# Wide-head attention: TensorE's program written out for all 64 tiles in place of a loop

### What is the reference?

```python
x = x + _L0_attn_ref(_layernorm(x), ...)
x = x + _L0_xattn_ref(_layernorm(x), ctx_1024, ctx_1024, mask, ...)
x = x + _L0_ffn_ref(_layernorm(x), ...)
x = x + _L1_attn_ref(_layernorm(x), L1_attn_Wq, L1_attn_Wk, L1_attn_Wv, L1_attn_Wo, L1_attn_bo)
x = x + _L1_xattn_ref(_layernorm(x), ctx_1024, ...)
x = x + _L1_ffn_ref(_layernorm(x), ...)

def _L1_attn_ref(x, Wq, Wk, Wv, Wo, bo):
    q = split_heads(x @ Wq)
    k = split_heads(x @ Wk)
    v = split_heads(x @ Wv)
    q = apply_rope(q)
    k = apply_rope(k)
    sim = jnp.einsum('bid,bjd->bij', q, k) * scale
    sim = jnp.where(causal[None], sim, -jnp.inf)
    attn = jax.nn.softmax(sim, axis=-1)
    out = jnp.einsum('bij,bjd->bid', attn, v)
    return out @ Wo + bo
```

### What was edited?

TensorE's program in the wide-head stage no longer goes through `pipeline`: Python calls the step 69 times, so all 64 tiles and the 5 steps behind them are written out and every count that TensorE waits for is a constant. Buffers, stages, their order in a step, and the programs of the other engines are unchanged.

```diff
@@ -1586,7 +1586,8 @@
                     if has(i - behind, NT):
                         stage(i, i - behind, (u - behind) % 4)
 
-            pipeline(pe, NT, step, LAST, 4, 8)
+            for i in range(NT + LAST):
+                step(i, i % 4)
 
         @block.scalar
         def _(act):
```

### Where does the old version spend its time?

One profiled execution on the slowest core, in us unless ns is written; L12 is line 12 of the kernel. 1 busy time (PEld: TensorE's weight loads), 2 busy tenths in 40 slices (PEclk: granted clock), 3 DMA queues, 4 the chain that ended last, 5 costly groups with the idle time before them and its releaser, 6 DMA issues. The chain is left out here.

```text
span 1842.0 us, 63683 instructions
## 1 busy us (share of the span) xinstructions
PE 1608.1 (87%) x24719; PEld 1351.6 (73%) x24719; DVE 1431.7 (78%) x3215; ACT 955.5 (52%) x2012; POOL 1407.0 (76%) x1253
## 2 busy tenths in 40 slices
PE   4999999999998554799999999999999779829886
PEld 2788888777777544677787888888888558829776
DVE  6888888888886752788899888888888475678764
ACT  3688877777874413355455444444444361136554
POOL 3877788888886544888999988888888536777776
PEclk9999999999999757899999999999999878959999
DMA  8000041000000323444443444343434136452222
GB/s 256 16 10 6 9 172 33 20 17 17 17 14 2 98 58 86 117 111 114 121 121 96 97 98 98 96 98 97 97 97 98 40 110 208 143 172 81 74 75 56
DMA packets 155072, 154.03 MB, mean 84 GB/s; under 512 B 37246, under 2 KB 106944, under 8 KB 154160
## 3 DMA queue, kind: packets, MB, share of 16 engines
q1 hardware_dynamic: 140528, 130.91, 26.2%
q0 software_dynamic: 6704, 15.61, 2.9%
q10 hardware_dynamic: 7696, 5.71, 1.2%
HBM read 58.77 MB, written 26.71 MB: 46 GB/s over the span
## 5 line engine op out<-in xcount | busy, mean ns | idle before, releaser
L1454 POOL TENSOR_TENSOR wa_rot<-wa_rot,wa_cross 128x1024 f32<-128x1024 f32 x128 | 305.6, 2387 | 52.9 <-DVE wa_cross L1666 52.6
L413 POOL TENSOR_TENSOR sa_sd<-sa_sd,sa_mx 128x1024 f32<-128x1024 f32 x128 | 245.1, 1915 | 86.6 <-DVE sa_mx L662 86.4
L1663 DVE TENSOR_TENSOR wa_rot<-wa_ps_qk,cos 128x1024 f32<-128x1024 f32 x128 | 155.6, 1216 | 43.5 <-PE wa_ps_qk L1520 43.5
L1619 ACT COPY wa_pt<-wa_ps_svt 128x1024 f32<-128x1024 f32 x64 | 65.0, 1015 | 230.7 <-PE wa_ps_svt L1556 230.7
L662 DVE TENSOR_REDUCE sa_mx<-sa_sd 128x16 f32<-128x1024 f32 x128 | 154.7, 1208 | 0.0
L1460 POOL TENSOR_TENSOR wa_sd<-wa_sd,wa_mx 128x1024 f32<-128x1024 f32 x64 | 121.8, 1902 | 38.4 <-DVE wa_mx L1679 38.3
L1520 PE MATMUL wa_ps_qk<-wa_xt,l_wk 128*128 128x128 f32 x1024 | 136.6, 289 | 11.0 <-DVE wa_cross L1666 10.9
L542 PEld LDWEIGHTS sa_ps_o<-sa_vbd,sa_pt 128*64 128x64 f32 x4096 | 135.9, 138 | 11.4 <-issue 8.0
L542 PE MATMUL sa_ps_o<-sa_vbd,sa_pt 128*64 128x18 f32 x4096 | 140.0, 211 | 1.8 <-DVE sa_o L691 1.8
L1520 PE MATMUL wa_ps_qk<-wa_xt,l_wq 128*128 128x128 f32 x1024 | 134.2, 285 | 6.4 <-DVE wa_cross L1666 4.1
L531 PE MATMUL sa_ps_st<-ident,sa_sd 128*128 128x128 f32 x1024 | 135.9, 276 | 4.3 <-ACT sa_sd L603 1.5
(11 more groups left out here) (313 smaller groups left out, 4226.1 us busy)
## 6 DMA issues: line engine op xcount, KB each, us to landing
wa_whole<-wa_rot SPq DMA_DIRECT2D x1024, 64.0 KB, 2.0
choice_dram<-sa_zero_rows SPq DMA_DIRECT2D x32, 256.0 KB, 3.4
choice<-choice_dram SPq DMA_DIRECT2D x32, 256.0 KB, 3.5
x_res<-in_x_dram SPq DMA_DIRECT2D x16, 256.0 KB, 6.6
sa_ctx_t<-in_ctx_t_dram SPq DMA_DIRECT2D x64, 64.0 KB, 1.8
c_index<-in_index_dram SPq DMA_DIRECT2D x2, 2048.0 KB, 7.8
xn_dram<-c_xn SPq DMA_DIRECT2D x16, 256.0 KB, 2.9
cs_ctx_t<-in_ctx_t_dram SPq DMA_DIRECT2D x16, 256.0 KB, 3.0
```

The source lines that it names most:

```text
L413: pool.tensor_tensor(sd[:, v % 4], sd[:, v % 4], mx[:, v % 4].unsqueeze(2).to_broadcast([P, H0, SEQ]), ALU.subtract).then_inc(sub_ready, 1)
L1454: pool.tensor_tensor(rot[n][:, v % 2], rot[n][:, v % 2], cross[n][:], ALU.add)\
L1663: dve.tensor_tensor(rot[n][:, v % 2].rearrange("p f j t -> p (f j) t"), src.rearrange("p f j t -> p (f j) t"), bc(k.cos[:], 1, 2 * QUADS), ...
```

### How fast was the old version?

| what | before |
|---|---|
| median of 3 runs | 1845.39 us (1843.26 to 1845.54) |
| the profiled execution, its own time | 1843.87 us |
| its span | 1842.0 us |
| PE (TensorE matmuls) busy | 1608.1 us, 87% |
| PEld (TensorE weight loads) busy | 1351.6 us, 73% |
| DVE (VectorE) busy | 1431.7 us, 78% |
| POOL (GpSimd) busy | 1407.0 us, 76% |
| ACT (ScalarE) busy | 955.5 us, 52% |

### What was predicted before the run?

TensorE was taken to bound the wide-head stage from 1000 us on; removing 13 loop jumps of 0.22 us saves 2.9 us, so 1845.4 - 2.9 = 1842.5 us, 8 times in 10 between 1839.0 and 1846.5.

### What happened to the run time?

New time over old: 1.0208, so slower.

The change makes the kernel slower: 1882.6 us (median of 8, 1878.6 to 1884.57) against 1844.49 us (median of 8) for the kernel before, a ratio of 1.0208 with a 95% interval of 1.0192 to 1.0224. That is 38 us. The profiled execution has a span of 1880.0 us.

The account below looks back on a forecast made before the run.

Parts of the forecast that it names:

- the loop's jump costs 0.22 us and 2.9 us go in all: TensorE's loop in the wide-head attention: 13 back jumps of 0.22 us each are removed, 2.9 us in sum.
- register waits cost nothing: TensorE's waits on register values: a written-out tile takes 10.78 us, as in the loop, so constants make nothing cheaper.
- TensorE bounds the stage from 1000 us on: Wide-head attention from 1000 us: PE busy 99.5 to 99.7 of each 100 us, DVE 84, POOL 87.
- fetching straight code did not slow the written-out part: Tile already written out in the kernel before, 775.06 to 785.84 us: 10.78 us, as in the loop, so fetching costs nothing.
- slower would come by fetches delaying the moves: Code fetched over the DMA engines carrying rot to whole delays scores: 1850 us at one 2.14 us wait per four bodies; chance 0.11.

### Why was the prediction wrong?

**The main cause.** The kernel became 38 us slower because TensorE's straight-line code has to be fetched by DMA, and each 16 KB packet of instructions holds up one DMA issue of SyncE, which then takes 1474 ns in place of 583. SyncE issues 16 moves from `rot` to `whole` for each tile, which filled 9.3 of 10.8 us already; 1.5 packets a tile used up what slack it had, and TensorE's scores waited 46.7 us for the moves in place of 5.2. With all tiles written out and two of SyncE's 16 moves left out the kernel took 1838.97 us although it fetched just as much; with the same moves left out of the kernel before it took 1840.66 us, and the kernel before itself took 1841.83 us beside them. So here the fetches cost only through SyncE's full queue.

**That the loop's jump costs 0.22 us and 2.9 us go in all: right for TensorE's own time, and of no use.** With two of SyncE's 16 moves left out, a tile takes 10.84 us with the loop and 10.78 us written out, which is about 3 us over 56 tiles.

**That register waits cost nothing: right.** Between two waits on the moves a written-out tile takes 10.78 us, as one within the loop's body did.

**That TensorE bounds the stage from 1000 us on: right for the kernel before, but it hid the next bound.** TensorE was busy for 99.5 of 100 us, and the other engines that the profile shows as busy were at 84 and 87 or less. SyncE isn't among them, since issuing a DMA counts as no busy time. Its queue waited for rotated tiles for only 28.3 of 400 us: 0.8 us of slack a tile, or 7%.

**That fetching straight code did not slow the written-out part: this step failed.** It was read from one tile, from 775 to 786 us, whose length was that of the loop's tiles. Three of the next four tiles waited for moves, 1.27, 0.32 and 2.14 us, and the trace before has 14 long issues in the stage, each beside an instruction packet. Two of the waits, in the timeline of PE in the kernel before:

```profile
801.84 1.16 PE L1546 MATMUL wa_ps_svt<-wa_whole 64*64 64x64 f32 x64 [1.27 <-DMA wa_whole<-wa_rot]
...
813.02 1.16 PE L1546 MATMUL wa_ps_svt<-wa_whole 64*64 64x64 f32 x64 [0.32 <-DMA wa_whole<-wa_rot]
```

The one clean tile was clean because the moves still had a lead. Its scores began at 778.9 us, 3.7 us after their last move had landed; the next ones had a lead of 1.3 us, and those at 801.8 us had to wait. The forecast put the cost of fetching at nothing from that tile; what it cost TensorE in the kernel after was 0.73 to 0.76 us a tile from tile 14 on.

**That slower would come by fetches delaying the moves: the right wait, priced too low and put in the wrong place.** Slower had a chance of 0.11 in all. One wait of 2.14 us had been read from the trace before; it has five, 5.2 us in all. The case was priced at one wait of 2.14 us in every fourth body of the loop, giving 1850 us; for one such wait in every body it had 30 us, less 2.9. Measured were 45 waits, 46.7 us in all, about three to every four tiles and 1.0 us each. The forecast sought the harm in the DMA engines that carry the data, and those were at a share of 0.40 or less from 1000 us on in both kernels. The loss came through the time that SyncE needs to issue a move, which the forecast did not count.

### What carries over to other kernels?

Before writing out a loop of TensorE's, count its code as DMA traffic: here a loop body of 100 KB stayed in the engine and cost 0.22 us a jump, one of 200 KB was fetched on every pass and cost 3.5 us at each jump, and straight code brought 25 KB a tile. Then look at who issues DMAs at that time: sum the issue times of its queue over a period, and what it waits for. An issuer without waits of its own is a bound that the busy shares don't show, and here using up its 7% of slack cost 38 us where the loop's jumps had cost 2.9.

### What did the runs show of the hardware that had not been expected?

- Each instruction packet of 16 KB on queue 8 (1254 ns in the mean) held up one DMA issue of SyncE, which took 1474 ns instead of 583 in the mean and ended 0.37 us behind the packet's end in the median. In the kernel after this held for 95 packets of 95. Not every issue that a packet touches is held: 77 others, which had begun about 0.2 to 0.6 us before the packet, kept their usual length, and in all 77 cases the next one was held. What inside the chip holds the issue was not tested. The Trainium skill ("DMA: Bandwidth & Descriptors", section "Issuing engines are not separate DMA queues") says that DMAs started by ScalarE, SyncE or GpSimd run on the same 16 DMA engines and interleave there. That an instruction packet shares one of them with a move would fit the held issue and the late landings, but it is a guess that no run here shows.
- With a loop body of 200 KB each of six jumps left TensorE idle for 3.3 to 3.7 us. Around one of them the granted clock of a stretch of 5 us was 0.66, a mix of its two levels, 1.2 and 2.4 GHz, and the first 32 matmuls behind the stall took 2.84 and 2.83 us per 16 in place of 2.05 and 1.95. Behind the last of the six, after a stall of 3.6 us, they took no longer than usual, and the granted clock of 1371 to 1378 us was 1.00; the difference is not explained.
